# Opening of a two-layer graph attention kernel: first loads and first products in another order, the norm of W summed by a matmul

### What is the reference?

```python
# x: (8, 2048, 256) float32, adj: (2048, 2048) int32 (about 0.8% of it set, diagonal set)
def _layernorm(x, eps=1e-5):
    m = mean(x); v = var(x)                        # over the last axis
    return (x - m) / sqrt(v + eps)

def layer0(x, adj, W1, W2, W3):
    h1, h2, h3 = x @ W1, x @ W2, x @ W3            # (8, 2048, 256) each
    e = leaky_relu(h1 @ h2.T, 0.2)
    e = where(adj > 0, e, -1e12)
    return relu(softmax(e, -1) @ h3)

def layer1(h, adj, W, a):                          # 4 heads of 64
    q = (h @ W).reshape(B, N, H, D)
    e = (q @ a[:D])[:, :, None] + (q @ a[D:])[:, None, :]
    e = where(e >= 0, e, 0.2 * e)
    e = where(adj > 0, e, -9e15)
    return elu(softmax(e, axis=2) @ q)

x = _layernorm(x + layer0(x, adj, W1, W2, W3))
x = _layernorm(x + layer1(x, adj, W, a))
```

### What was edited?

The host lays out x, its transpose and the weights by partition, so that each load reads one run per partition, and W1 and W2 are one load. That load is issued first, then the first block of x's transpose, then W3. W, a and all four quarters of x are issued ahead of the low transposes of tile 0; the edges of tiles 2 and 3 stand between those of tiles 0 and 1. The first block of x is split in two halves, and y's first block needs only the first half. A and y are made ahead of h3, the units of h3 stand between and behind the banks of tile 0's scores, and 50 warming matmuls stand in place of 110. W's products with a are two wide multiplications and two reductions in row tile 1 (the loop's pass t = 0) in place of 16 small operations within the masks of tile 0; the norm is summed over partitions by a matmul with ones. The first mask of tile 1 and the edge biases stand between the splits of tile 0. In the second stage the weighing and the low part of v for heads 2 and 3 come 3 or 4 masks earlier.

```diff
-            for b in range(NB):
-                sp.dma_start(xT_in[:, b], xT[:, b * BANK:(b + 1) * BANK].rearrange("(k p) n -> p k n", p=P)
-                             ).then_inc(xT_loaded[b], 16)
-                if b == 0:
-                    sp.dma_start(w3_in, W3.rearrange("(k p) d -> p k d", p=P)).then_inc(w3_loaded, 16)
-                    for dst, src in ((w1T_in, w1T), (w2T_in, w2T)):
-                        sp.dma_start(dst, src.rearrange("(k p) c -> p k c", p=P)).then_inc(w12_loaded, 16)
+            def load_xT(b):
+                sp.dma_start(xT_in[:, b], xT[b]).then_inc(xT_loaded[b], 16)
+
+            sp.dma_start(w12_in, w12).then_inc(w12_loaded, 16)
+            load_xT(0)
+            sp.dma_start(w3_in, W3).then_inc(w3_loaded, 16)
+            for b in range(1, NB):
+                load_xT(b)
             for half in range(2):
                 load_edges(0, half)
-            sp.dma_start(w_in, W.rearrange("(k p) d -> p k d", p=P)).then_inc(w_loaded, 16)
-            sp.dma_start(a_rows.rearrange("p s d -> p (s d)"), a.partition_broadcast(P)).then_inc(w_loaded, 16)
+
             def load_turned_edges(n):
                 j, half = divmod(n, 2)
                 if n > 1:
...
 
             def load_x(quarter):
                 tiles = slice(quarter * NT // 4, (quarter + 1) * NT // 4)
-                sp.dma_start(x_all[:, tiles], x[tiles.start * P:tiles.stop * P].rearrange("(t p) c -> p t c", p=P)
-                             ).then_inc(x_loaded[quarter], 16)
+                sp.dma_start(x_all[:, tiles], x[:, tiles]).then_inc(x_loaded[quarter], 16)
 
             load_turned_edges(0)
             load_turned_edges(1)
             for half in range(2):
                 load_edges(1, half)
-            load_x(0)
-            for half in range(2):
-                load_edges(2, half)
+            sp.dma_start(w_in, W).then_inc(w_loaded, 16)
+            sp.dma_start(a_rows.rearrange("p s d -> p (s d)"), a.partition_broadcast(P)).then_inc(w_loaded, 16)
+            for quarter in range(4):
+                load_x(quarter)
             for half in range(2):
                 turn_low(0, half)
+                load_edges(2, half)
             for t in range(NT - 1):
                 if t == S_PART_AT[0]:
                     store_s(0)
                 load_turned_edges(2 * t + 2)
                 if t == S_PART_AT[0]:
                     spread_s(0)
-                if t + 3 < NT:
+                if 0 < t < NT - 3:
                     for half in range(2):
                         load_edges(t + 3, half)
                 turn_low(t + 1, 0)
+                if t == 0:
+                    load_edges(3, 0)
                 if t < NT - 2:
                     load_turned_edges(2 * t + 3)
                 turn_low(t + 1, 1)
-                if t < 3:
-                    load_x(t + 1)
+                if t == 0:
+                    load_edges(3, 1)
             load_turned_edges(2 * NT - 1)
             store_s(1)
...
 
-            pool.wait_ge(norm_full, 1)
-            nc.gpsimd.partition_all_reduce(square_sum[:, 1:2], square_sum[:, 0:1], P,
-                                           bass.bass_isa.ReduceOp.add).then_inc(square_sum_full, 1)
             pool.wait_ge(square_sum_full, 1)
...
 
+            def spread_norm():
+
+                pe.wait_ge(norm_full, 1)
+                pe.wait_ge(ones_made, 1)
+                pe.wait_ge(h3_lo_full, H3_UNITS)
+                nc.tensor.matmul(x1_ps[:, 0:1], st.ones[:], square_sum[:, 0:1], start=True, stop=True).then_inc(norm_spread, 1)
+
             def turn_s_part(part):
 
...
             pe.wait_ge(ident16_ready, 1)
-            keep_warm(110)
+            keep_warm(50)
+            make_a()
+            make_y(0)
             make_h3(0)
-            make_a()
+            make_e(0, 0)
             make_h3(1)
-            make_y(0)
+            make_e(0, 1)
             make_h3(2)
+            make_e(0, 2)
             make_h3(3)
-            make_e(0, 0)
-            make_e(0, 1)
-            make_e(0, 2)
-            make_h3(4)
             make_e(0, 3)
-            make_h3(5)
-            make_h3(6)
+            for unit in range(4, H3_UNITS):
+                make_h3(unit)
             for t in range(NT):
...
                     make_q(t - 1)
                 make_pv_high(t, 3)
+                if t == 0:
+                    spread_norm()
...
+            def high_xT_half(half):
+
+                cols = slice(half * BANK // 2, (half + 1) * BANK // 2)
+                act.wait_ge(xT_loaded[0], 16)
+                nc.scalar.activation(xT_hi[:, 0, :, cols], xT_in[:, 0, :, cols], ACT.Copy
+                                     ).then_inc((xT_first_hi, xT_hi_full[0])[half], 1)
+
...
 
-            high_xT(0)
-            high_h3(0)
+            high_xT_half(0)
             act.wait_ge(a_made, 1)
             nc.scalar.activation(a_hi[:].rearrange("p k c -> p (k c)"), y_ps[:], ACT.Copy).then_inc(a_hi_full, 1)
+            high_xT_half(1)
+            act.wait_ge(w3_loaded, 16)
+            nc.scalar.activation(w3_hi, w3_in, ACT.Copy).then_inc(w3_hi_full, 1)
+            high_y(0)
+            high_xT(1)
+            high_h3(0)
+            high_xT(2)
             high_h3(1)
-            high_xT(1)
-            high_y(0)
-            high_xT(2)
+            high_xT(3)
             high_h3(2)
-            high_xT(3)
-            for unit in range(3, 6):
-                high_h3(unit)
+            high_h3(3)
             leaky(0, 0)
+            high_h3(4)
             leaky(0, 1)
             leaky_maximum(0)
-            high_h3(6)
+            high_h3(5)
             exponentials(0, 0)
             exponentials(0, 1)
+            high_h3(6)
             high_h3(7)
...
                 if t > 0:
                     copy_q(t - 1)
+                if t < NT - 2:
+                    linked(2 * t + 1)
                 if t == 0:
                     extended_w()
-                if t < NT - 2:
-                    linked(2 * t + 1)
...
 
+            def low_xT_half(half):
+
+                cols = slice(half * BANK // 2, (half + 1) * BANK // 2)
+                dve.wait_ge((xT_first_hi, xT_hi_full[0])[half], 1)
+                nc.vector.tensor_tensor(xT_lo[:, 0, :, cols], xT_in[:, 0, :, cols], xT_hi[:, 0, :, cols], ALU.subtract
+                                        ).then_inc((xT_first_lo, xT_lo_full[0])[half], 1)
...
-                if n == 0:
-                    for b in range(NB):
-                        dve.wait_ge(xT_lo_full[b], 1)
+                if n in (0, 2):
+                    dve.wait_ge(xT_lo_full[n // 2], 1)
...
+                if t == half == 0:
+                    for b in range(NB // 2, NB):
+                        dve.wait_ge(xT_lo_full[b], 1)
...
-            def extend_w(k):
-
-                if k == 0:
+            def extend_w(side):
+
+                if side == 0:
                     dve.wait_ge(w_loaded, 32)
-                for s in range(2):
-                    for h in range(H):
-                        cols = slice(h * D, (h + 1) * D)
-                        nc.vector.tensor_tensor_reduce(
-                            out=products[:, k, s, cols], in0=w_in[:, k, cols], in1=a_rows[:, s, :], scale=1.0,
-                            scalar=0.0, op0=ALU.mult, op1=ALU.add,
-                            accum_out=w_ext[:, k, C + s * H + h:C + s * H + h + 1]).then_inc(logit_columns, 1)
+                nc.vector.tensor_tensor(products[:, side].rearrange("p k (h d) -> p (k h) d", h=H),
+                                        w_in.rearrange("p k (h d) -> p (k h) d", h=H),
+                                        a_rows[:, side, :].unsqueeze(1).to_broadcast([P, KC * H, D]), ALU.mult
+                                        ).then_inc(products_full, 1)
+                dve.wait_ge(products_full, side + 1)
+                nc.vector.tensor_reduce(w_ext[:, :, C + side * H:C + (side + 1) * H],
+                                        products[:, side].rearrange("p k (h d) -> p k h d", h=H), AX.X, ALU.add
+                                        ).then_inc(logit_columns, 1)
+
+            def square_w():
+                dve.wait_ge(logit_columns, 1)
                 nc.vector.tensor_tensor_reduce(
-                    out=products[:, k, 2, :], in0=w_in[:, k, :], in1=w_in[:, k, :], scale=1.0, scalar=1e-30,
-                    op0=ALU.mult, op1=ALU.add, accum_out=squares[:, k:k + 1]).then_inc(squares_full, 1)
-                if k == KC - 1:
-                    dve.wait_ge(squares_full, KC)
-                    nc.vector.tensor_reduce(square_sum[:, 0:1], squares[:], AX.X, ALU.add).then_inc(norm_full, 1)
+                    out=products[:, 0].rearrange("p k c -> p (k c)"), in0=w_in.rearrange("p k c -> p (k c)"),
+                    in1=w_in.rearrange("p k c -> p (k c)"), scale=1.0, scalar=1e-30, op0=ALU.mult, op1=ALU.add,
+                    accum_out=square_sum[:, 0:1]).then_inc(norm_full, 1)
...
```

(141 more changed lines are left out.)

### What does the profiler show before the change?

The page is one execution under the profiler, slowest core; times in us unless marked ns, Lnnn a source line. Parts: engine busy times, 40 slices in busy tenths (PEclk is TensorE's granted clock), DMA queues, the critical chain, the costliest instruction groups (busy, mean ns, idle before and its releaser), DMA issues.

```text
span 393.3 us, 14187 instructions; the slowest of 8 cores (389.9 to 393.3 us)
## 1 busy us (share of the span) xinstructions
PE 370.7 (94%) x6189; PEld 307.7 (78%) x6189; DVE 328.7 (84%) x689; ACT 292.9 (74%) x372; POOL 40.0 (10%) x59
## 2 busy tenths in 40 slices
PE   7898899999999999999999989899999989999991
PEld 7755656776678667776786678799999989999991
DVE  2389498688786996888888986899999999999985
ACT  2437666696678666987897896899999989896143
POOL 0130000010111010101110111001000000100022
PEclk9999999999999999999999999899999999999998
DMA  7957679689696696896996635136201510410014
GB/s 198 269 156 218 165 149 304 217 203 277 179 257 200 166 205 196 165 301 173 210 244 170 91 99 115 45 98 86 71 18 56 100 17 5 44 19 3 6 43 174
DMA packets 51719, 56.15 MB, mean 143 GB/s; under 512 B 35965, under 2 KB 41290, under 8 KB 51274
## 3 DMA queue, kind: packets, MB, share of 16 engines
q1 hardware_dynamic: 51082, 53.66, 52.2%
q0 software_dynamic: 576, 1.60, 4.1%
HBM read 43.12 MB, written 2.14 MB: 115 GB/s over the span
## 4 chain that ended last, share of the span: by engine, by line
PE 51%; DVE 22%; ACT 12%; issue 11%; DMA 2%; POOL 1%; POOLq 0%; DVEq 0%; ACTq 0%
PE e_ps L393 17%; ACT masks L1271 9%; PE out_ps L448 6%; PE out_ps L440 6%; PE out_ps L441 6%; DVE masks L1381 4%; DVE masks L1379 4%; PE pT_ps L426 3%; PE x_ps L469 3%; PE acc L1177 3%; PE pT_ps L353 2%; PE y_ps L376 2%; DMA v<-values 2%; DVE x_all L1500 1%; DVE values L1439 1%
## 5 line engine op out<-in xcount | busy, mean ns | idle before, releaser
L1177 PE MATMUL acc<-v,masks 128*128 128x65 f16 x4096 | 128.6, 193 | 2.0 <-DVE v L1445 1.2
L1177 PEld LDWEIGHTS acc<-v,masks 128*128 128x128 fp8e4 x4096 | 128.1, 97 | 2.5 <-DVE v L1445 1.3
L1271 ACT ACTIVATE masks<-probs,d_huge 128x2048 fp8e4<-128x2048 f32 (+1 forms) x58 | 98.7, 1786 | 1.4 <-PE acc L1177 1.4
L440 PE MATMUL out_ps<-h_hi,pT_hi 128*128 128x257 f16 x256 | 59.8, 274 | 0.9 <-ACT gat L602 0.9
L441 PE MATMUL out_ps<-h_lo,pT_hi 128*128 128x256 f16 x256 | 59.6, 273 | 0.0
L393 PE MATMUL e_ps<-xT_hi,y_hi 128*128 128x512 f16 x128 | 48.5, 379 | 2.7 <-DVE y_lo L716 1.8
L393 PE MATMUL e_ps<-xT_hi,y_lo 128*128 128x512 f16 x128 | 48.5, 379 | 0.0
L393 PE MATMUL e_ps<-xT_lo,y_hi 128*128 128x512 f16 x128 | 48.5, 379 | 0.0
L594 ACT ACTIVATE pT_hi<-pT_ps 128x512 f16<-128x512 f16 x64 | 38.0, 594 | 8.5 <-PE pT_ps L426 8.3
L753 DVE CUSTOM_DVE_ANT_0 probs<-e_ps,edge_bias 128x512 f32<-128x512 f32 x64 | 43.4, 681 | 0.2 <-PE e_ps L393 0.2
L1379 DVE SCALAR_TENSOR_TENSOR masks<-masks,adjT 128x1024 int32<-128x1024 int32 (+1 forms) x40 | 40.3, 1006 | 0.8 <-ACT masks L1271 0.6
(11 more groups left out here) (149 smaller groups left out, 543.6 us busy)
## 6 DMA issues: line engine op xcount, KB each, us to landing
adj_in<-adj SPq DMA_DIRECT2D x32, 512.0 KB, 5.1
adjT_in<-adj_turned SPq DMA_DIRECT2D x32, 512.0 KB, 5.6
probs<-s_rows SPq DMA_DIRECT2D x24, 128.0 KB, 2.9
probs<-xT SPq DMA_DIRECT2D x4, 512.0 KB, 11.3
x_all<-x SPq DMA_DIRECT2D x4, 512.0 KB, 7.4
out<-x_all SPq DMA_DIRECT2D x16, 128.0 KB, 1.8
v<-values POOLq DMA_DIRECT2D x12, 130.0 KB, 3.1
q<-w SPq DMA_DIRECT2D x2, 256.0 KB, 8.5
```

What stands on the lines that cost most here:

```text
L440: nc.tensor.matmul(out_ps[:, 0:C + 1], w_hi, h3_hi[:, j, :], start=(j == 0), stop=False)
L1177: ins = nc.tensor.matmul(into, weights, v[:, h % 2, l, j, m], start=(first and unit == m == l == 0), stop=True, skip_group_check=True)
L1271: nc.scalar.activation(mask_bytes[:, slot(NT * h + j), 0, cols, j % 2], s_row, ACT.Relu, bias=d_huge[:, h, j:j + 1], scale=HUGE, saturate= ...
```

### What were the times without the change?

| what | before |
|---|---|
| time, median of 3 runs | 395.16 us (394.67 to 395.58) |
| the profiled execution's own time | 395.14 us |
| its span, core 0, the slowest | 393.3 us |
| spans of the 8 cores | 389.9 to 393.3 us |
| TensorE busy, whole span | 370.7 us (94%) |
| VectorE, ScalarE, GpSimd busy | 328.7, 292.9, 40.0 us |
| from 20.60 to 37.00 us: TensorE, VectorE busy | 14.79, 15.10 us |
| from 37.00 to 50.00 us: TensorE, VectorE busy | 10.26, 7.49 us |
| from 50.00 to 62.40 us: TensorE, VectorE busy | 11.44, 11.26 us |
| from 75.00 to 250.00 us: TensorE, VectorE busy | 171.81, 145.28 us |
| DMA of the first 10 us | 198 GB/s |
| chain of waits, shares of the span | PE 51%, DVE 22%, ACT 12%, issue 11% |

### What did the forecast say?

TensorE, 98% busy from 75 us to the first layer's end, was taken as the bound, so only the ramp counted. Gains of 3.5 + 3 + 0.1 = 6.6 us gave 388.5 us, between 385.3 and 391.7.

### Faster or slower?

About level: a run takes 0.49% less time than it did.

| | before | after |
|---|---|---|
| median of 20 runs each | 395.39 us | 393.43 us |
| ratio, 95% interval | | 0.9951 (0.9933 to 0.9968) |
| profiled execution: time, slowest core's span | 395.14, 393.3 us | 394.58, 392.7 us |
| mean span of the 8 cores | 391.4 us | 390.2 us |
| the same, mean of all executions with spans on record | 391.3 us | 390.1 us |

"Output of tile t" is the start of ScalarE's relu of that tile, read from every core's timeline. The kernel is 4.8 us ahead at tile 0 and 0.4 us ahead at tile 1. It gets 1.2 us back in tile 2, loses 0.3 us in tile 3, and is 1.3 us ahead at tile 15. This mean hides a split: cores 0 and 6, the two slowest of the kernel before, are 4.9 and 3.5 us ahead at tile 15, the six others between 0.5 us behind and 1.6 us ahead.

A forecast was written before the change was run, and what follows sets the result against it.

The forecast's parts named there:

- 50 warming matmuls end near 6.6 us, scores start near 13.3 us, 7.4 us earlier: In the ramp: 50 warming matmuls end near 6.6 us; A, y, copies and hops follow; scores start 7.4 us earlier.
- Three more h3 units take back 3.9 us, the waits between 20.7 and 62.4 us give 3: Behind the scores' start: h3 units leave 3.5 us of 7.4; about 5 us of TensorE idle gives back 3.
- The scores that the prediction has at 62.44 us as tile 2's: Ramp before the change: tile 2's scores were taken to start at 62.44 us, the end of the stretch with waits.
- Whatever moves the start forward comes off the end, provided nothing later binds: First layer from 75 us: TensorE busy 98%, about 12.5 us per row tile, so an earlier start shortens the end.
- The way to slower that was named: Tiles 0 and 1: x's 2 MB ahead stalls TensorE about 8 us, giving 396.5 us; chance of slower 0.04.
- The earlier low parts of v save 0 to 0.3 us: Low parts of v made earlier save at most TensorE's little wait for them, 0 to 0.3 us; 0.1 in the sum.

### Why the prediction of 388.5 us was wrong

The main cause of the outcome: the change moves two things at once. It puts the loads of tile 3's edges (rows of the adjacency matrix) behind the low transposes of tile 1 (DMA transposes of the low half of the probabilities), and it puts the edge biases of tile 2, which free the buffer of these loads, behind VectorE's splits of tile 1. The last half of these edges then leaves at 45.6 to 48.4 us and lands 8.7 to 10.2 us later, VectorE waits 3.9 to 6.3 us for it, and of the 4.8 us that the opening had gained, 0.4 is left at tile 1's output. With the edge loads and tile 2's biases both put back to their old places, tile 1's output came 4.6 us earlier, and two executions took 388.76 and 391.08 us. With x's loads put back as well the kernel took 389.32 us, 0.9846 (0.9804 to 0.9888) of the kernel before. That is 0.8 us above the forecast of 388.5 us, so the forecast fits a kernel without this loss, though one of its terms was too large, as follows.

Point by point:

- "50 warming matmuls end near 6.6 us, scores start near 13.3 us, 7.4 us earlier": right. On core 0 the warming ended at 6.2 us, the product of W1 and W2 followed at once, and scores started at 12.31 us, 8.4 earlier; in the mean of the cores they started 7.6 us earlier.
- "Three more h3 units take back 3.9 us, the waits between 20.7 and 62.4 us give 3": too much. With the earlier start this makes 6.5 us, and tile 0's output came 4.8 us earlier in the mean of the cores. The waits were read on core 0, and there they gave 2.9 us: VectorE's 3.27 us for the norm and TensorE's 1.81 us for y_lo both went. But in the kernel before these two waits stood on cores 0 and 6 only, and in the mean of the cores the waits gave about 1.1 us (4.8 us at tile 0, less the 7.6 of the earlier start, plus the 3.9 given back). The scores that the prediction has at 62.44 us as tile 2's are tile 3's; tile 2's begin at 48.66 us, behind the wait for y_lo.
- "Whatever moves the start forward comes off the end, provided nothing later binds": this step failed. Something did bind, in the loop's second pass: VectorE's wait of 3.9 to 6.3 us for tile 3's edges, for which the sum had no term. The diff showed what moved: the edges of tiles 2 and 3 behind the low transposes, and the biases behind the splits. In the changed kernel the late bias holds the buffer of the last half until 44.9 to 45.7 us, the transpose ahead in the queue delays its issue by 0.7 to 2.9 us more, and it lands 8.7 to 10.2 us after that. With both orders put back the edge halves leave at 38 to 40 us.
- The way to slower that was named, x's 2 MB ahead of the low transposes and tile 2's edges, had the right stage and, for the larger wait, the wrong load. The low transposes did come late: TensorE waited 0.3 to 4.3 us for them on seven cores, and on no core before. The larger wait was VectorE's, for tile 3's edges. With x's loads put back alone the kernel took 394.82 us, no better, and VectorE waited 6.6 instead of 4.3 us on core 0. With all of x kept ahead and only the edges and biases put back, tile 1's output came 4.6 us earlier, so the order of the edges and not x's place was the cause. The engines were not full everywhere: on core 0 they moved 72 GB/s from 40 to 45 us, on core 2 263 GB/s, and both cores had the wait.
- "The earlier low parts of v save 0 to 0.3 us": right, in that no gain beyond it can be told. TensorE's wait of 1.1 to 1.2 us for v near 320 us went, and its waits for masks near 295 us grew from at most 1.9 us to 2.4 to 3.5 us. The second stage takes 151.2 us instead of 151.1, and with the old places put back alone the kernel took 394.24 us, 0.9971 (0.9947 to 0.9994), which overlaps the changed kernel's 0.9951 (0.9933 to 0.9968).

What the loss is made of was split further. The queue's order alone put back gave 392.52 us, 0.992 (0.9887 to 0.9954), which overlaps the changed kernel's interval; the mean span of the cores over all executions fell from 390.1 to 388.1 us. No core waited for edges then, but TensorE waited 0.8 to 4.3 us in all for tile 0's and 1's transposes. The biases alone put back gave 398.29 us, 1.0073 (1.0044 to 1.0103), and a mean span of 392.1 us. Both together gave 386.3 us of mean span. So the order of the transfers is worth 2.0 us of this span by itself, and the early bias another 1.8 us, but only once that order is right; before that it costs 2.0 us. Open is how much of the 9.9 us in which the last edge half landed on core 0 is the transposes' own time on the DMA engines and how much the 1 MB that left beside them; no run separated the two.

### What carries over to other kernels?

When a change reorders transfers on one issuing queue, list for each load what the entries ahead of it wait for, and price the load by the last of those waits plus everything that leaves in the same burst. Here a 512 KB edge half landed 4.3 to 6.0 us after its issue ahead of the transposes and 8.7 to 10.2 us behind them. Put loads that feed a later stage ahead of transfers that wait for compute, and move the compute that frees their buffer ahead as well: one without the other gave less, or made it slower. A gain at the start of a pipeline is only a gain when the first passes of the steady loop have been checked for what they load. And a wait that is read on one core is worth its full length only if the other cores have it too: compare all of them before it goes into a sum.

### What did the runs show of the hardware?

TensorE's granted clock fell to its lower level (1.2 GHz of 2.4) behind waits of only about 2 us (1.8 to 2.5 in these runs), and not every time, which spreads the cores. In the changed kernel core 0 waits 2.26 us for masks at 294 us and is then at half clock for about 7 us; the windows show it (stretch, length, busy times of the engines, then clock, DMA share, GB/s):

```profile
294.30 3.16 PE L1224 MATMUL acc<-v,masks 128*128 128x65 f16 x64 [2.26 <-DVE masks L1428]
```

```profile
288.00:292.00 4.00, 4.00 (x134) 3.91 (x130) 4.00 (x4) 4.00 (x3) 0.00 (x0) 1.00 0.02 4
292.00:296.00 4.00, 1.74 (x43) 1.70 (x42) 3.93 (x7) 4.00 (x3) 0.98 (x2) 0.88 0.62 86
296.00:300.00 4.00, 3.29 (x61) 3.13 (x59) 3.96 (x5) 4.00 (x3) 0.49 (x1) 0.50 0.57 100
300.00:304.00 4.00, 4.00 (x109) 4.00 (x107) 3.96 (x6) 1.31 (x2) 0.49 (x1) 0.77 0.75 121
```

From tile 15's output to the end, cores 0, 2 and 7, which had such a stretch, took 151.9 to 152.2 us; cores 1, 3, 4 and 5 took 150.4, of which core 5 had half as long a stretch there and the others none; core 6 took 151.6 without one. In the kernel before no core's clock fell there, and all took 150.9 to 151.4. So in these two executions the new places of the low parts gain some 0.7 us on four cores and lose about as much on three that had the lower clock, and the time is that of the slowest core; with the old places put back another execution took 151.1 to 152.7 us, so the size is within the scatter. On core 3 the wait of 2.31 us for a transpose at 56.85 us has the same trace, a clock of 0.62 from 56 to 60 us. Core 2 waited 2.37 us at 56.72 us and kept 1.00. Core 3:

```profile
56.85 1.36 PE L453 MATMUL out_ps<-h_hi,pT_lo 128*128 128x257 f16 x6 [2.31 <-DMA pT_lo<-probs]
```

```profile
56.00:60.00 4.00, 3.15 (x12) 1.73 (x13) 2.01 (x3) 0.00 (x0) 0.00 (x0) 0.62 0.77 282
```

The Trainium skill, page "TensorE: Matmul & The Clock Gate", section "What's actually happening", says that the throttled clock is the default and that activity releases it, and that 1.2 and 2.4 GHz are the two states seen. The rows agree: where a whole stretch stands at one level it is 0.50 or 1.00, and waits of 2.26 and 2.31 us stand ahead of the two falls.
